# Graph-network kernel: rank lookups from a count table in two 16-bit halves, edge network without its copies of rows and keys

**Trace summary.** One profiled execution on the slowest core, in us unless ns is written; L12 is line 12 of the kernel. 1 busy time (PEld: TensorE's weight loads), 2 busy tenths in 40 slices (PEclk: granted clock), 3 DMA queues, 4 the chain that ended last, 5 costly groups with the idle time before them and its releaser, 6 DMA issues. The chain is left out here.

```text
span 4925.1 us, 86363 instructions
## 1 busy us (share of the span) xinstructions
PE 4036.6 (82%) x24324; PEld 3356.2 (68%) x24324; DVE 3799.8 (77%) x11922; ACT 3282.4 (67%) x7353; POOL 2992.9 (61%) x2761
## 2 busy tenths in 40 slices
PE   5799999996877669999999799999999999999300
PEld 3466666664555469999999778787777787777200
DVE  6899999996888679898998666666666666666564
ACT  6888888884555346666666577677777777777575
POOL 1055555557777555555555467877777777777432
PEclk9999999998999889999999999999999999999655
DMA  4244444447766579999999856667766776666696
GB/s 103 50 153 147 153 148 152 149 144 172 206 194 198 186 259 361 349 365 364 353 365 348 288 140 148 151 154 152 153 152 149 153 154 153 151 154 150 194 407 266
DMA packets 717991, 1007.95 MB, mean 205 GB/s; under 512 B 186918, under 2 KB 591354, under 8 KB 704238
## 3 DMA queue, kind: packets, MB, share of 16 engines
q0 software_dynamic: 160768, 323.45, 29.7%
q10 hardware_dynamic: 245565, 375.01, 20.9%
q1 hardware_dynamic: 311309, 305.32, 19.7%
HBM read 572.02 MB, written 431.82 MB: 204 GB/s over the span
## 5 line engine op out<-in xcount | busy, mean ns | idle before, releaser
L1454 PE MATMUL bank<-w0r,n_x1T 128*128 128x406 f32 x4704 | 906.1, 352 | 42.4 <-ACT n_pa L1502 41.3
L1454 PEld LDWEIGHTS bank<-w0r,n_x1T 128*128 128x128 f32 x4704 | 870.8, 190 | 65.1 <-ACT n_pa L1502 62.4
L638 POOL DMA_INDIRECT DS<-payload,rank_int x392 | 384.5, 981 | 570.1 <-DVE rank_int L803 480.0
L1601 POOL DMA_INDIRECT out_x<-u_sums,u_row x392 | 636.6, 1624 | 144.2 <-issue 120.6
L1653 PE MATMUL bank<-u_h,w1r 128*108 128x512 f32 (+1 forms) x2646 | 683.0, 402 | 0.0
L1330 POOL DMA_INDIRECT n_cg<-CT,n_last x392 | 448.1, 1143 | 174.4 <-issue 95.2
L1653 PEld LDWEIGHTS bank<-u_h,w1r 128*108 128x108 f32 (+1 forms) x2646 | 438.9, 172 | 127.5
L435 PE MATMUL bank<-wst,xT 128*128 128x264 f32 x2352 | 427.9, 318 | 85.0 <-DVE xT L427 85.0
L879 POOL DMA_INDIRECT xg<-XP,ds x392 | 422.8, 1079 | 121.1 <-issue 116.9
L1583 POOL DMA_INDIRECT u_pa<-PA,u_rows x392 | 388.3, 991 | 168.0 <-issue 122.1
L1653 PE MATMUL bank<-w2r,u_h 108*128 108x256 f32 x3528 | 479.1, 280 | 0.0
(11 more groups left out here) (311 smaller groups left out, 10401.4 us busy)
## 6 DMA issues: line engine op xcount, KB each, us to landing
PA<-n_pa ACTq DMA_DIRECT2D x98, 816.0 KB, 6.0
PB<-n_pb ACTq DMA_DIRECT2D x98, 812.0 KB, 9.0
XP<-xps ACTq DMA_DIRECT2D x98, 528.0 KB
CT<-ct ACTq DMA_DIRECT2D x98, 528.0 KB, 3.6
n_xp<-XP SPq DMA_DIRECT2D x98, 528.0 KB
xin<-in_x SPq DMA_DIRECT2D x97, 512.0 KB
n_x<-in_x SPq DMA_DIRECT2D x97, 512.0 KB
out_x<-n_x ACTq DMA_DIRECT2D x97, 512.0 KB, 4.7
```

The lines of the kernel that those rows point to most:

```text
L638: pool.indirect_dma_start(out=DS, out_offset=bass.IndirectOffsetOnAxis(ap=ri[s][:, j:j + 1], axis=0), in_=PD[:, g * G + j, :], in_offset=N ...
L1454: o = nc.tensor.matmul(acc, xT[s][p][:, k, e], w0r[q][:, 2 * half + k, :], start=(n == 0), stop=(n == len(terms) - 1))
L1601: pool.indirect_dma_start(out=out, out_offset=bass.IndirectOffsetOnAxis(ap=si[s][:, j:j + 1], axis=0), in_=yo[s][:, j, :], in_offset=None, ...
```

**Old kernel.**

| | before |
|---|---|
| median of 3 runs | 4923.02 us |
| the runs | 4922.62, 4927.27, 4923.02 us |
| the profiled execution | 4927.23 us, its span 4925.1 us |
| busy, share of the span | PE 82%, PEld 68%, DVE 77%, ACT 67%, POOL 61% |

**Computes.**

```python
edge_index = stack([src, dst])
# layer 0: graph attention, 4 heads; softmax over the edges of each dst
att = leaky(s_src[src] + s_dst[dst] + e_att)
out = segment_sum(x_proj[src] * softmax_by_dst(att), dst) + bias
x   = layernorm(x + out)
# layer 1: edge network; here senders are src, receivers are dst
h = concat([x[dst], x[src]])        # order by the reference's arguments
h = tanh(h @ W0 + b0); h = tanh(h @ W1 + b1); h = h @ W2 + b2
h = h * (edge_attr_128 @ Wg)
x = layernorm(x + segment_sum(h, key) / max(count(key), 1))
```

**Change tried.** In the rank stage the fp32 copy of the table becomes two 16-bit tiles, a high half (ScalarE's copy, now rounded to fp16) and a low half (a new VectorE subtraction, `table_low`, of the high half from the bank); the turned one-hots become fp16; each lookup is two fp16 products that are summed in the bank; and TensorE's update of the table waits for the low half. In the edge network the gathers take their row numbers, and the selection its keys, in place from the tiles that hold those of all groups; the two VectorE copies of a group and GpSimd's wait for one of them go.

```diff
             with ph:
-                tab = [alloc(ph, f"table{k}", [P, NT]) for k in range(2)]
-                oT = [alloc(ph, f"ohloT{k}", [P, G * P]) for k in range(2)]
+                tab = [[alloc(ph, f"table{k}{q}", [P, NT], f16) for q in range(2)] for k in range(2)]
+                oT = [alloc(ph, f"ohloT{k}", [P, G * P], f16) for k in range(2)]
                 OT, UB, XO = B[3][:, 0:G * P // 2].bitcast(f16), (B[4], B[5]), (B[2], B[7])
...
                 r_pay, r_ch = sem("r_pay"), sem("r_chain")
-                r_src, r_keys = sem("r_src_onehot"), sem("r_pad_keys")
+                r_src, r_keys, r_low = sem("r_src_onehot"), sem("r_pad_keys"), sem("r_table_low")
                 with nc.Block(no_gpsimd_drain=True) as block:
...
                             need(act, r_look, G * (g - 1))
-                            nc.scalar.copy(tab[s][:], B[0][:, 0:NT]).then_inc(r_tab, 1)
+                            nc.scalar.copy(tab[s][0][:], B[0][:, 0:NT]).then_inc(r_tab, 1)
...
                         def body(g, s, i, last):
-                            pe.wait_ge(r_tab, g + 1)
+                            pe.wait_ge(r_low, g + 1)
                             for j in range(G):
...
                                 need(pe, r_rank, G * g + j - 1)
-                                nc.tensor.matmul(UB[j % 2][:, 0:NT], oT[s][:, j * P:(j + 1) * P], tab[s][:], start=True, stop=True)\
-                                    .then_inc(r_look, 1)
+                                for q in range(2):
+                                    o = nc.tensor.matmul(UB[j % 2][:, 0:NT], oT[s][:, j * P:(j + 1) * P], tab[s][q][:],
+                                                         start=(q == 0), stop=(q == 1))
+                                o.then_inc(r_look, 1)
                                 if j < G - 1:
...
+                        def table_low(g, s):
+                            dve.wait_ge(r_tab, g + 1)
+                            nc.vector.tensor_tensor(tab[s][1][:], B[0][:, 0:NT], tab[s][0][:], ALU.subtract).then_inc(r_low, 1)
+
                         for j in range(G):
                             one_hots(0, 0, j, r_oh, (0,))
+                        table_low(0, 0)
                         low_x(dve, 0, 0)
...
                                     low_x(dve, g + 1, 0)
+                                if j == 2 and not late(g, 1):
+                                    table_low(g + 1, 1 - s)
                                 evacuate_x(dve, g, s, i, j, XO[j % 2])
...
         with ph:
-            ix = [alloc(ph, f"u_rows{s}", [P, 2, G], i32) for s in range(2)]
-            kf = [alloc(ph, f"u_key{s}", [P, G]) for s in range(2)]
             pa = [alloc(ph, f"u_pa{s}", [P, G, AW]) for s in range(2)]
...
             ed_ld, gath, o_st = sems("u_e_loaded"), sems("u_gathered"), sem("u_out_added")
-            v_init, v_ix, v_sum, v_chain, k_ld = sem("u_init"), sem("u_rows"), sem("u_sum"), sem("u_chain"), sems("u_keys_loaded")
+            v_init, v_sum, v_chain, k_ld = sem("u_init"), sem("u_sum"), sem("u_chain"), sems("u_keys_loaded")
             p_t, p_e, p_l, p_q, p_c = (sem("u_transposed"), sem("u_e_transposed"), 
...
                 def _(pool):
-                    def gather(s, j):
+                    def gather(g, s, j):
                         for q, (buf, table, w) in enumerate(((pa, PA, AW), (pb, PB, F0))):
...
                                 out=buf[s][:, j, 0:w], out_offset=None, in_=table,
-                                in_offset=bass.IndirectOffsetOnAxis(ap=ix[s][:, 1 - q, j:j + 1], axis=0))\
+                                in_offset=bass.IndirectOffsetOnAxis(ap=KI[:, 1 - q, g * G + j:g * G + j + 1], axis=0))\
                                 .then_inc(gath[s], 16)
...
                     def free(g):
-                        pool.wait_ge(v_ix, g + 1)
                         need(pool, v_sum, 4 * (g - 1))
...
                         for j in range(G):
-                            gather(g, j)
+                            gather(g, g, j)
...
                                 if not late(g, 2):
-                                    gather(s, j)
+                                    gather(g + 2, s, j)
                             for j in (2 * h, 2 * h + 1):
...
-                    def rows(g, s):
-                        nc.vector.tensor_copy(ix[s][:], KI[:, :, bass.ds(g * G, G)]).then_inc(v_ix, 1)
-
-                    rows(0, 0)
-                    rows(1, 1)
                     for s in range(2):
...
-                    def keys(g, s):
-                        nc.vector.tensor_copy(kf[s][:], KF[1][:, bass.ds(g * G, G)]).then_inc(v_chain, 1)
-
                     def select(g, s, i):
                         dve.wait_ge(k_ld[s], 16 * (i + 1))
-                        c.at(base0 + 2 * g + 1)
-                        c.wait()
+                        if late(g, 1):
+                            dve.wait_ge(v_chain, base0 + GROUPS)
                         need(dve, p_c, 2 * g)
...
                             a, b = 2 * h, 2 * h + 1
-                            nc.vector.scalar_tensor_tensor(sel[:, h, 0, :], kb[s][:, a * P:b * P], kf[s][:, a:a + 1],
+                            nc.vector.scalar_tensor_tensor(sel[:, h, 0, :], kb[s][:, a * P:b * P], KF[1][:, g * G + a:g * G + a + 1],
                                                            upto[:], ALU.is_equal, ALU.mult, accum_out=cnt[s][:, a:a + 1])
                             o = nc.vector.scalar_tensor_tensor(sel[:, h, 1:3, :].rearrange("p m n -> p (m n)"),
-                                                               kb[s][:, a * P:(b + 1) * P], kf[s][:, b:b + 1], prior[:],
+                                                               kb[s][:, a * P:(b + 1) * P], KF[1][:, g * G + b:g * G + b + 1], prior[:],
                                                                ALU.is_equal, ALU.mult, accum_out=cnt[s][:, b:b + 1])
...
-                        c.at(base0 + 2 * g + 1)
+                        c.at(base0 + g + late(g, 1))
                         dve.wait_ge(v_sel, g + 1)
...
                         c.step(nc.vector.tensor_scalar(cnt[s][:], cnt[s][:], 1.5, OOB, ALU.is_gt, ALU.mult))
-                        nc.vector.tensor_tensor(si[s][:], cnt[s][:], kf[s][:], ALU.add).then_inc(v_si, 1)
+                        nc.vector.tensor_tensor(si[s][:], cnt[s][:], KF[1][:, bass.ds(g * G, G)], ALU.add).then_inc(v_si, 1)
...
                             low0(g + 1, 1 - s, 0)
-                        if not late(g, 3):
-                            rows(g + 3, 1 - s)
                         if not early(g, 1):
...
                         if late(g, 1):
-                            nc.vector.memset(kb[s][:, TAIL_TILES * P + TAIL_ROWS:], -1)
-                        keys(g, s)
+                            nc.vector.memset(kb[s][:, TAIL_TILES * P + TAIL_ROWS:], -1).then_inc(v_chain, 1)
                         low1(g, s, 2)
...
                     add_rest(0, 0)
-                    rows(2, 0)
                     add_first(1, 1, 0)
```

**Predicted.** VectorE was taken to bound the rank stage, GpSimd the edge network. The subtraction's 46 us, less at most 12.5 us given back, made 33 us slower, with 0 to 3 us counted for the edge network: 4955 us, range 4932 to 4972.

**After the run.**

| | before | after |
|---|---|---|
| median, 19 runs each | 4924.56 us | 4940.78 us |
| lowest to highest | 4911.41 to 4936.24 | 4928.13 to 4955.18 |
| profiled execution | 4927.23 us, span 4925.1 | 4937.63 us, span 4935.9 |

A forecast was written before the change was run, and what follows sets the result against it.

The forecast's parts named there:

- The cost of the subtraction: Rank stage, VectorE: one more operation a group, 392 columns out of PSUM, estimated at 0.47 us, 46 us over 98 groups.
- TensorE's saving is worth little: Rank stage: 784 cheaper fp16 lookup products save TensorE about 126 us, most of which only lengthens its wait for VectorE.
- What is given back: Rank stage: VectorE's wait for the lookup, at most 12.5 us ahead of `find`, is returned; sum 33 us slower.
- the 32 us ahead of the eviction: Rank stage: VectorE's 32 us wait before the eviction was to stay, as that chain holds no lookup.
- the 36.3 us that TensorE's weight load waits there: Rank stage: 36.3 us before TensorE turns the next one-hots, taken as TensorE waiting for VectorE.
- The delay of TensorE's next chain: Rank stage: the subtraction comes before its group's last one-hots, so it delays TensorE's next chain as well; no separate size.
- The edge network: GpSimd is the limit there; the copies removed from VectorE lie in its slack, counted as 0 to 3 us.
- the 115.5 us of gaps before the scatters: Edge network, GpSimd: 115.5 us of gaps before 298 scatters, taken as nearly all issue.
- the row shown: Edge network, VectorE: removed copies priced at 336 ns for keys, less for rows.
- The strongest other way: Rank stage: all VectorE's idle 55 us goes, 46 less 55 us, about 4914 us; chances same 0.16, faster 0.09.

**Why the prediction was right.**

The forecast was slower, 4955 us in a range of 4932 to 4972; the kernel went from 4924.56 to 4940.78 us, ratio 1.0031 [1.0023, 1.004]. Direction and stage were right; the size, 32 us, was twice the measured 16.2, by one term of the sum. The main cause is the one that was named: in the rank stage the change gave VectorE, which sets the pace there, one more operation a group, the subtraction that makes the table's low half, at a place where hardly any idle time of VectorE takes it in. Without that operation the stage fell from 907.1 to 860.9 us, against 889.4 us before the change, and the kernel was faster than before (ratio 0.9946 [0.9928, 0.9964]).

**The cost of the subtraction: right.** It was put at 0.47 us a group, 46 us in all, between the prices of two other reads of PSUM. It measured 557 ns, 0.47 us from its start to the next start, and 46.3 us of VectorE's busy time in the stage. The Trainium skill, VectorE: DVE Perf Modes, section "The TRN2 errata — SBUF-src ops pay a fixed extra latency per instruction", gives an fp32 `tensor_tensor` of N columns as (N + 151) / 0.96 ns, by which an estimate for 392 columns is 566 ns. The trace has 557 ns, though this one reads PSUM and writes fp16, a case for which the formula is not stated.

**TensorE's saving is worth little: right.** About 126 us were to leave TensorE and mostly turn into waits. Its busy time in the stage fell by 105.6 us, from 804.4 to 698.8; its products' wait for the next one-hots went from 0 to 83.4 us, and that for low halves of x from 85.0 to 118.5 us. Behind the saving stands this: two fp32 product records of 392 columns, which are one lookup, took 0.82 us, and two fp16 ones 0.51 us. The Trainium skill, FP8 and Floating Point Precision, section "TensorE Precision Notes", says that true fp32 takes four passes through the array; the trace has two records for an fp32 product, each 0.33 us behind the last, twice the 0.17 us of an fp16 one (four in 0.83 us), which agrees.

**What is given back: the term that was mis-sized.** The prediction took at most the 12.5 us that VectorE waited ahead of `find`, and said that the 32 us ahead of the eviction stay, as the chain that ends them holds no lookup. Both steps fail.

The first was worth 20.9 us: a stage with the subtraction but fp32 lookups took 928.0 us, the changed one 907.1. An instruction that waits loses its gap and also the overlap of 0.08 us with the one in front, so `find` starts 0.35 us behind the eviction instead of 0.56.

The second gave 7.7 us, as adding the subtraction alone cost 38.6 us and not 46.3. The chain to the eviction holds no lookup, but it starts behind one: before the change TensorE was still at the group's last lookup when the last one-hots were ready, and turned them 0.46 us behind their start; with fp16 lookups, or with the one-hots delayed by the subtraction, it did so 0.37 to 0.38 us behind it. The prediction read the 36.3 us that TensorE's weight load waits there as TensorE waiting for VectorE; its products had no idle time before that step at all. The 32.0 us of gap ahead of the eviction became 23.9 us with the subtraction alone, 24.2 us with the fp16 lookups alone, and 25.3 us with both.

So 46.3 less 20.9 less 7.7 gives 17.7 us, where 33 us was forecast. These terms are differences of the same measured stages, so that they add up to the measured 17.7 us is no proof of its own; the overlap and the queueing, 20.6 us and 7 to 8 us by the start times, are.

**The delay of TensorE's next chain: right, but given no price, and it is most of the cost.** The prediction said that the subtraction, ahead of the group's last one-hots, delays TensorE's next chain too. Moved behind those one-hots, with the same instructions, the stage took 874.4 us, 32.7 us less, and the kernel beat the one before (ratio 0.9961 [0.9944, 0.9978]). Of the 46.2 us that the subtraction costs against a stage without it, 13.5 are left. Ahead of the one-hots it delays the start of TensorE's chain, and VectorE still waits 25.3 us for that chain's first projection; behind them it fills the wait.

**The edge network: right.** GpSimd's gathers, scatters and the gaps between its issues fill that stage, so operations taken from VectorE give nothing that shows. Rows and keys in place, alone, measured 0.999 [0.9977, 1.0004]; a gather took 987 and 976 ns against 990 and 970 ns. Two readings of the rows were loose: 23.5 of the 115.5 us of gaps before the scatters were waits for a DMA, but all of them behind 4500 us, at the end of the stage; and the row shown prices the copy of keys alone (the copy of row numbers took 154 ns).

**The strongest other way** was that all of VectorE's idle time goes, 46 less 55 us. It did not: the idle time fell from 54.0 to 34.4 us, 19.7 us, and with the overlap that came back 28.6 of the 46.3 us were taken in. With the subtraction placed later only 10.8 us of idle time were left, and the kernel was faster than before.

**What to carry to other kernels.**

Price an operation that is added to the engine that sets the pace by where it stands in the loop, not by its length alone. Where that engine does not wait, it costs its full start-to-start time, and it can hold back the other engine's chain as well; behind the instruction that starts the other engine's chain, where the pacing engine would wait for that chain anyway, the wait takes it in: here the place alone was worth 32.7 us, more than the change lost. What the change frees on another engine is worth only the waits of the pacing engine that it ends. Count such a wait as its gap plus the overlap that a waiting instruction loses, and ask of each chain not only what it holds but what it queues behind.

**What the runs showed of the hardware.**

- A VectorE instruction of this stage that does not wait starts 0.07 to 0.09 us before the end of the one in front; one that waits does not. With the waits for the projection gone, the same 3118 records had a busy time of 863.6 instead of 872.8 us, most of it, by estimate, this overlap.
- A gather by indirect DMA costs GpSimd the same whether its row numbers are a column of an 8-element tile or of the tile that holds those of all 98 groups (987 against 990 ns, 976 against 970 ns).
- The rank stage repeated closely: it took 889.4 and 889.3 us in two executions of its old form, 907.1 and 907.0 us in two of its new one, while the medians of the whole kernel carry intervals of 8 us and more. The length of the stage separates edits that the whole time barely does.
